# Two of layer 0's four shared tiles as three fp32r passes, with VectorE's work spread over a step's eight groups

## The edit

From strip 3 on, tiles 2 and 3 of layer 0 are computed as three fp32r passes each. Their products no longer go to `z` in SBUF, but one after the other into the PSUM bank `ps0`, as does the far product; ScalarE copies each to `z_hi` (fp32r) and VectorE subtracts to `z_lo` before the next product may overwrite the bank. VectorE's layer 0 work of a step is laid out anew: the product of the two whole tiles and the far product at the end of group 7 of the step before, the far remainder and the product of tile 2 in group 0, its remainder in group 1, the product of tile 3 in group 2, its remainder in group 3; tile and running sums of finished row tiles move to group 4. The tile slots become 9, 10, 11, 12, the first of them waits for both remainders, and the transposes of a new row tile use `ps_four` at slot 9. ScalarE's splits stand at slots 0 (far), 3 and 6. The weights get high and low parts in the prologue, and `h1` and `h2` reuse `x_shift`.

The diff, cut to its core:

```diff
 FAR_ROWS = 3 * FIELDS
 ACT_BANKS = 2
 VEC_BANKS = 4
-PIECES = 3
+PIECES = 4
+WHOLE = 2
+SPLIT = ST - WHOLE
+PLAIN_STRIPS = 3
 W1_PARTS = 4
 EARLY = 32
 GATHERS = 2
 POOL_STEPS = 5
 STTS = HALF * QUAD
 CUR = 3
-TILE_SLOTS = (7, 8, 10, 11)
+TILE_SLOTS = (9, 10, 11, 12)
+SPLIT_HIGH_SLOTS = (3, 6)
 FAR_SLOT = 13
-TURN_SLOT = 3
+TURN_SLOT = 9
 EARLY_TURN_SLOT = 2
 TOP_SLOTS = (7, 8, 10, 12)
-FAR_HIGH_SLOT = 7
+FAR_HIGH_SLOT = 0
+PLAIN_FAR_HIGH_SLOT = 7
 XS_SLOTS = (1, 5, 9, 15)
-FOUR_SLOT = 11
+FOUR_SLOT = 12
 FIRST_FOUR_SLOT = 8
 DMA = 16
...
         x_shift = sb("x_shift", [P, 2, 1 + ST, COLS])
         x_four = sb("x_four", [P, 2, COLS])
         z = sb("z", [P, 1 + ST, COLS])
+        z_hi = sb("z_hi", [P, SPLIT, COLS], F32R)
+        z_lo = sb("z_lo", [P, SPLIT, COLS], F32R)
+        w0_hi = sb("w0_hi", [P, SPLIT, MAPS], F32R)
+        w0_lo = sb("w0_lo", [P, SPLIT, MAPS], F32R)
         far = sb("far", [3 * FIELDS, COLS], F32R)
         cur0_hi = sb("cur0_hi", [P, CUR, COLS], F32R)
         cur0_lo = sb("cur0_lo", [P, CUR, COLS], F32R)
...
                 return max(0, unit + 1 + FIRST_LEAD)
             return min(UNITS, unit + 1 + min(LEAD, FIRST_LEAD + (unit + 1) // LEAD_STEP))
+        def far_high_slot(a):
+            if a < 0:
+                return FIRST_FAR_HIGH_SLOT
+            return FAR_HIGH_SLOT if a + 2 >= PLAIN_STRIPS else PLAIN_FAR_HIGH_SLOT
+
         def place(unit):
             pair, r = divmod(unit, HALF)
...
         def turned_in(a):
-            t, k = divmod(a + PER_TILE - 1, PER_TILE)
+            t, k = divmod(a + PER_TILE, PER_TILE)
             return t if k == 0 and 0 < t < TILES else None
         def turn_bank(first, last):
-            return act_sums[:, 0] if (first, last) == (0, 1) else ps0[:]
+            return act_sums[:, 0] if (first, last) == (0, 1) else ps0[:] if first else ps_four[:]
         block = ctx.enter_context(nc.Block())
...
             def copy_four(a):
                 s = a % 2
+                if turned_in(a - 3) is not None:
+                    act.wait_ge(x_copied, turned_in(a - 3) + 2)
                 act.wait_ge(four_in[s], (a // 2 + 1) * FOUR_DMAS * DMA)
                 act.wait_ge(z_ready, PIECES * a)
                 nc.scalar.copy(ps_four[:], x_four[:, s]).then_inc(four_ready, 1)
...
                     act.wait_ge(l0_done, a)
                 act.wait_ge(z_ready, PIECES * a + 2)
-                nc.scalar.copy(far[:], far_whole).then_inc(far_hi_ready, 1)
+                nc.scalar.copy(far[:], far_whole(a)).then_inc(far_hi_ready, 1)
+
+            def split_high(a, t):
+
+                act.wait_ge(l0_done, a)
+                act.wait_ge(z_ready, PIECES * a + 3 + t)
+                nc.scalar.copy(z_hi[:, t], ps0[:]).then_inc(z_hi_ready, 1)
             def step(a):
                 turn = turned_in(a)
...
                         scale_quad(j)
                     if slot in XS_SLOTS and (a + 2) % PER_TILE == 0 and 0 < a + 2 < STRIPS:
                         take_xs((a + 2) // PER_TILE, XS_SLOTS.index(slot))
-                    if slot == TURN_SLOT and turn is not None:
+                    if slot == TURN_SLOT + 1 and turn is not None:
                         copy_x(turn)
-                    if slot == (FAR_HIGH_SLOT if a >= 0 else FIRST_FAR_HIGH_SLOT) and a + 2 < STRIPS:
+                    if slot == far_high_slot(a) and a + 2 < STRIPS:
                         far_high(a + 2)
+                    if slot in SPLIT_HIGH_SLOTS and PLAIN_STRIPS <= a + 2 < STRIPS:
+                        split_high(a + 2, SPLIT_HIGH_SLOTS.index(slot))
                     if a == -1 and slot == FIRST_FOUR_SLOT:
                         copy_four(1)
                     if slot == FOUR_SLOT and a + 3 < STRIPS:
...
                     if a >= 1:
                         dve.wait_ge(l0_done, a)
                         dve.wait_ge(far_ready, a)
-                if piece == 1:
-                    nc.vector.tensor_tensor(z[0:FAR_ROWS, FAR], x_shift[0:FAR_ROWS, s, FAR], ps_four[0:FAR_ROWS],
+                    nc.vector.tensor_tensor(z[:, near], x_shift[:, s, near],
+                                            ps_four[:].unsqueeze(1).to_broadcast([P, WHOLE, COLS]),
+                                            ALU.mult).then_inc(z_ready, 1)
+                elif piece == 1:
+                    if a >= PLAIN_STRIPS:
+                        dve.wait_ge(acc0_done, a)
+                    nc.vector.tensor_tensor(far_whole(a), x_shift[0:FAR_ROWS, s, FAR], ps_four[0:FAR_ROWS],
                                             ALU.mult).then_inc(z_ready, 1)
                 else:
-                    tiles = near[piece // 2]
-                    nc.vector.tensor_tensor(z[:, tiles], x_shift[:, s, tiles],
-                                            ps_four[:].unsqueeze(1).to_broadcast([P, ST // 2, COLS]),
+                    t = 1 + WHOLE + piece - 2
+                    if a >= PLAIN_STRIPS:
+                        if piece == 2:
+                            dve.wait_ge(far_ready, a + 1)
+                        else:
+                            dve.wait_ge(z_lo_ready, SPLIT * (a - PLAIN_STRIPS) + 1)
+                    nc.vector.tensor_tensor(z[:, t] if a < PLAIN_STRIPS else ps0[:], x_shift[:, s, t], ps_four[:],
                                             ALU.mult).then_inc(z_ready, 1)
+
+            def split_low(a, t):
+                dve.wait_ge(z_hi_ready, SPLIT * (a - PLAIN_STRIPS) + t + 1)
+                nc.vector.scalar_tensor_tensor(out=z_lo[:, t], in0=ps0[:], scalar=1.0, in1=z_hi[:, t].bitcast(F32),
+                                               op0=ALU.mult, op1=ALU.subtract).then_inc(z_lo_ready, 1)
             def far_low(a):
                 dve.wait_ge(far_hi_ready, a + 1)
                 low = slice(2 * FIELDS, 3 * FIELDS)
-                nc.vector.scalar_tensor_tensor(out=far[low], in0=z[low, FAR, :], scalar=1.0, in1=far[low].bitcast(F32),
+                nc.vector.scalar_tensor_tensor(out=far[low], in0=far_whole(a)[low], scalar=1.0, in1=far[low].bitcast(F32),
                                                op0=ALU.mult, op1=ALU.subtract).then_inc(far_ready, 1)
             def take_cur0(a):
...
                 for m in range(HALF):
                     if a >= 0:
                         chain_quads(HALF * a + m)
-                    if a + 2 < STRIPS:
+                    if a + 2 < PLAIN_STRIPS:
                         if m < PIECES:
                             product(a + 2, m)
                         if m == 4:
                             far_low(a + 2)
+                    elif a + 2 < STRIPS:
+                        if m == 0:
+                            far_low(a + 2)
+                            product(a + 2, 2)
+                        if m == 1:
+                            split_low(a + 2, 0)
+                        if m == 2:
+                            product(a + 2, 3)
+                        if m == 3:
+                            split_low(a + 2, 1)
+                    if a + 2 < STRIPS:
                         if m == 6:
                             take_cur0(a + 2)
                             add(acc0, acc0_done, a + 2, ps0[:])
-                    if m == 3 and a >= 1 and (a + 2) % PER_TILE == 0:
+                    if m == 7 and PLAIN_STRIPS <= a + 3 < STRIPS:
+                        product(a + 3, 0)
+                        product(a + 3, 1)
+                    if m == 4 and a >= 1 and (a + 2) % PER_TILE == 0:
                         sum_dims0((a + 2) // PER_TILE - 1)
                     if m == (5 if a < STRIPS - 1 else 2) and a >= 1:
                         add1(a - 1)
                     if m == 5 and a == STRIPS - 1:
                         add1_half(0)
-                    if m == 7 and a >= 1 and a % PER_TILE == 0:
+                    if m == 4 and a > PER_TILE and a % PER_TILE == 1:
                         sum_dims1(a // PER_TILE - 1)
             dve.wait_ge(ids_in, 2 * DMA)
...
                 one.then_inc(x_turned, 1)
             def layer1(a, t):
-                pe.wait_ge(z_ready, PIECES * a + (1, 1, 3, 3)[t])
+                if a >= PLAIN_STRIPS:
+                    if t == 0:
+                        pe.wait_ge(z_lo_ready, SPLIT * (a - PLAIN_STRIPS + 1))
+                elif t == 0:
+                    pe.wait_ge(z_ready, PIECES * a + 1)
+                else:
+                    pe.wait_ge(z_ready, PIECES * a + max(1, t + 1))
                 if t == 0 and a >= 1:
                     pe.wait_ge(acc0_done, a)
-                nc.tensor.matmul(ps0[:], w0[:, t, :], z[:, 1 + t, :], start=(t == 0), stop=False)
+                if a < PLAIN_STRIPS or t < WHOLE:
+                    nc.tensor.matmul(ps0[:], w0[:, t, :], z[:, 1 + t, :], start=(t == 0), stop=False)
+                else:
+                    n = t - WHOLE
+                    nc.tensor.matmul(ps0[:], w0_lo[:, n], z_hi[:, n], start=False, stop=False)
```

(26 more changed lines are left out.)

## The computation

```python
x0 = prev = inputs                      # [512, 32, 32], gathered from 32 tables
for W in filters:                       # two layers, 128 maps each
    z = jnp.einsum('bhd,bmd->bhmd', x0, prev)
    b, h, m, d = z.shape
    z = z.reshape(b, h * m, d)
    cur = jnp.einsum('bpd,pn->bnd', z, W[0])
    cur = jax.nn.relu(cur)
    prev = cur
    outs.append(cur)
result = jnp.sum(jnp.concatenate(outs, axis=1), axis=-1)
...
h = jnp.concatenate([z, dense_ctx], axis=1)
h = jnp.maximum(h @ W_top1 + b_top1, 0.0)
h = jnp.maximum(h @ W_top2 + b_top2, 0.0)
y = h @ W_top3
```

## Baseline

| | before |
|---|---|
| median of 3 runs | 891.22 us (890.25 to 891.87) |
| the profiled execution's own time | 891.34 us |
| its span | 889.5 us |
| TensorE busy | 854.1 us (96%) |
| VectorE busy | 749.0 us (84%) |
| GpSimd busy | 721.7 us (81%) |
| ScalarE busy | 658.0 us (74%) |
| chain that ended last | TensorE 94% |

### Profiler output for the unedited kernel

The page is one execution under the profiler, slowest core; times in us unless marked ns, Lnnn a source line. Parts: engine busy times, 40 slices in busy tenths (PEclk is TensorE's granted clock), DMA queues, the critical chain, the costliest instruction groups (busy, mean ns, idle before and its releaser), DMA issues.

```text
span 889.5 us, 13353 instructions
## 1 busy us (share of the span) xinstructions
PE 854.1 (96%) x3482; PEld 648.2 (73%) x3482; DVE 749.0 (84%) x2296; ACT 658.0 (74%) x2200; POOL 721.7 (81%) x452
## 2 busy tenths in 40 slices
PE   0699999999999999999999999999999999999998
PEld 0267777777777777777777777777777777777874
DVE  0457898898988999888998989888989889899883
ACT  2187778777877788777878778777888778777752
POOL 6779988988888888888888888888887767777770
DMA  8770632016330442206330253305411063300000
GB/s 186 158 160 4 154 74 60 15 23 138 71 72 3 98 96 42 68 4 157 70 72 3 49 111 72 72 4 124 98 41 36 11 143 69 69 1 1 1 1 0
DMA packets 41521, 58.51 MB, mean 66 GB/s; under 512 B 22148, under 2 KB 29668, under 8 KB 37349
## 3 DMA queue, kind: packets, MB, share of 16 engines
q1 hardware_dynamic: 36869, 55.07, 27.1%
q0 software_dynamic: 4096, 2.11, 1.9%
q10 hardware_dynamic: 480, 0.49, 0.2%
HBM read 54.49 MB, written 3.15 MB: 65 GB/s over the span
## 4 chain that ended last, share of the span: by engine, by line
PE 94%; POOL 2%; DMA 1%; ACT 1%; issue 1%; DVE 0%; ACTq 0%; SPq 0%
PE vec_sums L671 13%; PE vec_sums L672 13%; PE vec_sums L673 13%; PE act_sums L671 13%; PE act_sums L673 13%; PE act_sums L672 13%; PE ps L661 12%; POOL emb L248 2%; PE ps L665 1%; PE vec_sums L775 1%; DMA x_shift<-x_rows 1%; ACT scaled L415 0%; PE ps L654 0%; DMA emb<-table,ids_sb 0%; DMA bases_sb<-bases 0%
## 5 line engine op out<-in xcount | busy, mean ns | idle before, releaser
L415 ACT ACTIVATE scaled<-act_sums,xs 128x128 f32<-128x128 f32 x2048 | 585.0, 369 | 170.8 <-PE act_sums L673 170.1
L587 DVE SCALAR_TENSOR_TENSOR cur<-vec_sums,xs,cur 128x128 f32<-128x128 f32 x1920 | 522.7, 341 | 38.3 <-PE vec_sums L673 36.7
L260 POOL TENSOR_TENSOR scaled<-scaled 128x1024 f32<-128x1024 f32 x192 | 461.0, 2401 | 96.1 <-ACT scaled L415 90.5
L671 PE MATMUL vec_sums<-w_lo,cur_hi 128*128 128x512 f32 x512 | 251.2, 491 | 0.3 <-DVE cur L587 0.3
L671 PE MATMUL act_sums<-w_lo,cur_hi 128*128 128x512 f32 x512 | 201.5, 394 | 2.9 <-DVE cur_lo L534 1.5
L672 PE MATMUL vec_sums<-w_hi,cur_hi 128*128 128x512 f32 x512 | 200.3, 391 | 0.0
L673 PE MATMUL vec_sums<-w_hi,cur_lo 128*128 128x512 f32 x512 | 200.1, 391 | 0.0
L673 PE MATMUL act_sums<-w_hi,cur_lo 128*128 128x512 f32 x512 | 199.8, 390 | 0.0
L672 PE MATMUL act_sums<-w_hi,cur_hi 128*128 128x512 f32 x512 | 199.5, 390 | 0.0
L248 POOL DMA_INDIRECT emb<-table,ids_sb x128 | 122.9, 960 | 34.7 <-issue 25.3
L661 PE MATMUL ps<-z,w 128*128 128x512 f32 x256 | 130.4, 592 | 2.0 <-DVE z L521 2.0
(11 more groups left out here) (69 smaller groups left out, 310.7 us busy)
## 6 DMA issues: line engine op xcount, KB each, us to landing
x_shift<-x_rows SPq DMA_DIRECT2D x128, 256.0 KB, 5.0
x_four<-x_rows SPq DMA_DIRECT2D x124, 64.0 KB, 2.0
x_shift<-x_rows SPq DMA_DIRECT2D x93, 64.0 KB, 5.2
x_rows<-xt SPq DMA_DIRECT2D x21, 128.0 KB, 2.2
emb<-table,ids_sb POOLq DMA_INDIRECT x128, 2.5
scaled<-w SPq DMA_DIRECT2D x4, 512.0 KB, 6.6
wt<-W_top SPq DMA_DIRECT2D x2, 512.0 KB, 6.0
x_rows<-xt SPq DMA_DIRECT2D x3, 96.0 KB, 2.1
```

The source lines that it names most:

```text
L260: nc.gpsimd.tensor_tensor(total, total, halves[:, n], ALU.add).then_inc(part_added, 1)
L415: last = nc.scalar.activation(scaled[:, p % 2, q, e % 2, i * MAPS:(i + 1) * MAPS], act_sums[:, j % ACT_BANKS, i * MAPS:(i + 1) * MAPS], AC ...
L587: nc.vector.scalar_tensor_tensor(out=cur1[:, c % 2, e, :], in0=vec_sums[:, unit % VEC_BANKS, i * MAPS:(i + 1) * MAPS], scalar=factor(c, QU ...
L671: nc.tensor.matmul(bank, hi, w1_lo[:, maps], start=True, stop=False)
```

## A guess before measuring

The prediction took TensorE to bound the kernel before; afterwards a 27.0 us loop through VectorE's late work would make TensorE wait about 1.5 us a step, adding 42 us over 29 steps: 933 us, between 908 and 948.

## Measured

The kernel now needs 5.5% more time.

| | before | after |
|---|---|---|
| median | 891.12 us (890.25 to 891.87, 4 runs) | 940.06 us (939.76 to 940.70, 4 runs) |
| after / before | | 1.055, 95% interval 1.0532 to 1.0569 |

A forecast was written before the change was run, and what follows sets the result against it.

The forecast's parts named there:

- TensorE bounds the kernel before; three fp32r passes save 0.19 us a tile: TensorE's steady steps: passes start every 0.227 us without a gap; an fp32 tile takes 0.87 us, three fp32r passes 0.68.
- 11 were forecast: TensorE's saving: 0.19 us from each of two tiles in 29 strips, 11 us in all, if nothing else gave way.
- VectorE's order matters more than its amount: VectorE's layer 0 work: most added work lands after group 7, whose chains end 0.55 us before slot 2 needs their banks.
- The new loop, 27.0 us a step: Step loop: VectorE 16.7 us until the tiles may start, TensorE 8.5 to the far matmul, 1.86 to the next remainder.
- 42 us were forecast for 29 steps: Whole kernel: TensorE's wait of about 1.5 us a step, over 29 steps, adds 42 us.
- The 1.5 us a step that the forecast calls TensorE's wait: TensorE in the new loop: it waits about 1.5 us in each step of 27.0 us; a step lasted 25.56 before.
- ScalarE's waits close a loop of similar length: ScalarE at slots 3 and 6: waits for the products close a similar loop, since it holds up its own two banks.
- The four banks absorb the late groups, 881 us: Rival: VectorE packs tighter, banks absorb late groups, only TensorE's saving is left, 881 us; faster by over 0.2% given 0.13.
- the room at slot 2, 0.55 us: Kernel before, slot 2: group 7's chains end at 447.85 us, only 0.55 us before slot 2 needs their banks.

## Afterwards

### Why the prediction was right, and where its sizes were off

**The main cause.** The change puts VectorE's new and moved work in one stretch, right where VectorE has least time to spare. With the product of the two whole tiles alone moved out of that stretch, and nothing taken away, the kernel took 909.28 us instead of 940.06. A step is a loop: VectorE's remainder `cur_lo` of layer 0, the chains of groups 7 and 0 to 3 with all the products and remainders between them, then TensorE's first tile, its four tiles and four slots up to the far matmul, then ScalarE's rounding and the next `cur_lo`. After the change this took 16.77 + 8.69 + 1.87 = 27.33 us by the trace, and a step took 25.56 us before it, when TensorE alone set it.

**TensorE bounds the kernel before; three fp32r passes save 0.19 us a tile.** Right, though a little less of it came through. In the trace after, where TensorE has waited before, a whole fp32 tile takes 0.86 us and three passes 0.70 or 0.68, so 0.16 to 0.18 a tile. With VectorE's late stretch lightened (no tile remainders, one column of the whole tiles' product and of the far remainder) a tile takes 0.87 us and three passes 0.68, the full 0.19. Of the 0.38 us that this makes in a step, 0.33 showed (25.56 - 25.23), and the kernel took 882.11 us, 9.1 below the kernel before where 11 were forecast. The Trainium skill, Perfetto Trace Analysis, section Identifying the Most-Contended Engine, warns that the busy share of matmuls tells little of how near TensorE is to its limit. This trace agrees: the share fell only from 96% to 93% while the kernel lost 49 us, since the records overlap; the starts of the passes told it.

**VectorE's order matters more than its amount.** Right. The amount grew too, by about 1.0 us a step over the whole kernel (749.0 to 778.9 us), but moving one product of 1.13 us, with the amount unchanged, took back 30.8 of the 48.9 us. After the late stretch VectorE waits 0.85, 1.22 and 0.44 us in one step, and that slack can't be used by work that is placed ahead of it. Leaving out the two tile remainders, 1.2 us a step of VectorE's work, brought 18 us, not 35: the kernel took 921.72 us. They stand behind the chains that TensorE waits for at slot 6, which came 10.59 us after `cur_lo` with and without them, and from there TensorE needs 5.58 us of its own to the first tile.

**The new loop, 27.0 us a step.** Right in its parts, and 0.3 us short in the sum. VectorE's stretch was put at 16.7 us and took 16.77, TensorE's at 8.5 and took 8.69 (the first tile after its wait starts more slowly: 1.12 us in its record against 1.02 for the next), the last part at 1.86 and took 1.87. Inside VectorE's stretch the far remainder was put at 0.95 us and took 0.72 from its start to the next; the product behind it and the last remainder, put at 0.6 each, took 0.73 each, and the five groups of chains 10.47 instead of 10.35, which made up for it. That the sum came so close is in part these misses cancelling. So 42 us were forecast for 29 steps and 48.9 came, 940.06 us against the 933 forecast. The 1.5 us a step that the forecast calls TensorE's wait is only what the step grows by: its own work shrank too, so it waits 27.33 - 25.23 = 2.1 us.

**ScalarE's waits close a loop of similar length.** Right about the length, not about the place. ScalarE waits 1.36 us for the far product at slot 0, which the forecast doesn't name; at slot 3 it doesn't wait, and at slot 6 0.72 us. TensorE's largest gap, 1.06 us beyond the usual distance from start to start, stands behind ScalarE's scaling. Yet three slots later TensorE waits another 0.13 us (452.01 - 451.65 - 0.23), and the chains of group 1 come just as late when ScalarE's wait is gone (10.58 us after `cur_lo` against 10.59): by that much ScalarE's path is the shorter one, and it sets nothing. With the far split one slot later, the wait and the gap were gone and the kernel took 940.15 us, as the gaps moved to the quads that wait for VectorE's chains. The Trainium skill, Perfetto Trace Analysis, section Optimization Strategy, advises to look for the gaps on the engine in question and for what blocks there. This trace agrees only in part: the first and largest gap named ScalarE, and taking away what it named changed nothing, because VectorE's same late stretch held up the next quads as well.

**The four banks absorb the late groups, 881 us.** This was named as the strongest way to the other side, and they don't. The forecast measured the room at slot 2, 0.55 us, but the added 1.7 us of products stand behind the chains that slot 2 needs. They delay the chains of group 0, which slot 4 needs. The kernel before had 451.12 - 449.92 = 1.20 us to spare there (VectorE's first start behind group 0, TensorE's first pass of slot 4), less than the 1.7 us:

```profile
449.92 1.21 DVE L521 TENSOR_TENSOR z<-x_shift,ps_four 128x1024 f32<-128x1024 f32 x1
```

```profile
451.12 0.39 PE L671 MATMUL vec_sums<-w_lo,cur_hi 128*128 128x512 f32 x1
```

About 881 us is what the kernel reaches when the late stretch is short (882.11 us).

### What to carry to other kernels

When several in-order engines share a few banks, a step has a loop through them, and the price of an operation is where it stands in the loop, not how busy its engine is. Find the stretch in which the helper engine never waits, and in it the last result that the bounding engine waits for on its way. Work ahead of that result costs its full length a step (1.13 us moved away, 1.12 us off the step). Work behind it costs only what goes beyond the bounding engine's own way to its next wait (0.6 of 1.2 us here), and behind the next wait of the helper it costs next to nothing as long as the slack there holds it. Before a gap is taken for a cause, check whether the same producer is late for the next consumer as well: here the gap of 1.06 us could be taken away and the time stayed.

### What was not expected of the hardware

VectorE's far remainder, 32 x 512, varied from 682 to 1478 ns before the change (median 1096), when both of its inputs were in SBUF, and took 689 to 691 ns after it, with the product in PSUM. The view by tile, first before, then after:

```profile
L528 DVE SCALAR_TENSOR_TENSOR far<-z,far x25: 682/1096/1478, 179.8 to 796.3; 32x512 fp32r<-32x512 f32 x25
```

```profile
L573 DVE SCALAR_TENSOR_TENSOR far<-ps,far x23: 689/690/691, 174.7 to 777.1; 32x512 fp32r<-32x512 f32 x23
```

The Trainium skill, SBUF — State Buffer, section SBUF: two separate sides, says that a VectorE operation with two SBUF inputs and a GpSimd operation that reads SBUF exclude each other from a shared port pair. This trace fits it (GpSimd, which adds in SBUF, was busy 81% of the span before and 77% after). Between the two kernels the operand was moved together with everything else, but the running sum shows the same inside the kernel before, where the same operation takes its first input now from SBUF and now from PSUM:

```profile
L544 DVE SCALAR_TENSOR_TENSOR acc<-cur,acc x19: 699/781/1027, 183.3 to 799.8; 128x512 f32<-128x512 f32 x19
L544 DVE SCALAR_TENSOR_TENSOR acc<-ps,acc x18: 680/681/682, 188.0 to 779.0; 128x512 f32<-128x512 f32 x18
```

So the second SBUF input goes with the longer and varying time. That GpSimd is what stretches it is not shown: no run here changes GpSimd's work alone.
